# Four raw weight buffers and an earlier xT_hi in the opening of a two-layer macaron kernel, and earlier q masks in its first attention

## The chip, the cores and the metric

The kernel runs on one core of a Trainium2 chip. The metric is device microseconds of one execution. The kernel before was timed three times: 1492.80, 1495.69 and 1497.98 us, median 1495.69.

## The reference

x has 2048 rows of 128 numbers in float32. Two layers run on it, each a "macaron": half a feed-forward layer, an attention, half a feed-forward layer, each on a layer norm of x (F0a, A0, F0b, then F1a, A1, F1b). The change touches F0a and A0.

```python
x = x + 0.5 * _L0_ffn_ref(_layernorm(x), w_gate, W1, b1, W2, b2)      # F0a
x = x + _L0_attn_ref(_layernorm(x), ...)                              # A0
x = x + 0.5 * _L0_ffn_ref(_layernorm(x), w_gate, W1, b1, W2, b2)      # F0b
...
def _L0_ffn_ref(x, w_gate, W1, b1, W2, b2):     # 8 experts, 128 -> 512 -> 128
    gate = softmax(flat_x @ w_gate.T)
    topk_scores, topk_idx = top_k(gate, 2)
    cw = (one_hot(topk_idx, 8) * topk_scores[..., None]).sum(axis=1)
    h = gelu(einsum('td,edh->teh', flat_x, W1) + b1)
    y = einsum('teh,ehd->ted', h, W2) + b2
    return einsum('ted,te->td', y, cw)
```

The attention (16 heads, causal, batches of the 2048 rows as one sequence) makes q and k of 8 numbers a head from low-rank products, half of them rotated, then softmax and values.

## The kernel before, in words

**Precision.** PE works in fp32r. Each operand is kept as an upper part (`_hi`, a copy rounded to fp32r) and a lower one (`_lo`, the rest), and a product is three matmuls, hi by hi, hi by lo, lo by hi (`split3`, L504 to L506). So every activation and every weight is split once: a copy on ACT and a subtraction on DVE or POOL.

**Order.** The program is written by hand, engine by engine, with semaphores. Each engine runs its own list strictly in order. The 2048 rows are four groups of 512 columns. In F0a the loop `f0_pe`, `f0_act`, `f0_dve` runs over the groups, and in a group over eight experts. While group g runs, the next group's prelude (layer norm, transposes, split, logits, routing) is fed in step by step: on DVE the table `F0_FIRST` says for group 0, expert by expert, how many prelude steps follow the first h_lo, the scaling, the second h_lo and the addition; `PE_AT` and `ACT_AT` say the places on PE and ACT. Preludes are generators, and `go_on` takes one step.

**Opening.** SP loads x's first four tiles, then per expert W1 and W2 into one of two raw buffers (`wraw`, two experts), waiting for `w0_done`, which counts the lower halves of weights that POOL has made. Expert e's weights are split into `W0`: the upper halves on ACT for experts 0 to 2 (`f0_split_act`, L747), on POOL for the others (L757), the lower ones always on POOL (`f0_split_pool`, L760). x's other twelve tiles are loaded behind expert 0's weights. ACT's list is: split expert 0, the gate weights' upper part, split expert 1, xT_hi (L496), split expert 2. DVE follows with xT_lo (L500), PE with the logits and then expert 0.

**Group 0 on DVE.** Per expert two h_lo (L829), a scaling (L837) and an addition (L845); between them the statistics of the three later groups at once (L451, L456), twelve steps of the inverse root (`inverse_root`, L411 to L427, tile `nt`), the normalisation of group 1 (xn, L474), its xT_lo, and the routing down to `cwpad` (L566).

**Attention 0.** Four quads of four heads, each with four groups of queries. A planner gives each step a time in blocks and sorts all of them; engines take the steps in that order. `TQ` transposes q on PE (L1319) and copies it to `qn_a` on ACT (L1415); `MASK` makes from `qn_a` four copies `qT_m`, one a head, on POOL (L1532), two in each step; PE multiplies them with k for the row maxima (L1327), DVE takes the maxima (L1457, L1460). `TB`, `qn_b` and `qT_b` are the same for the scores with the maximum taken off, of which ACT makes exponentials (L1434, tiles `prob` and `probx`). `CAUSAL` is POOL's select on the diagonal of those (L1522), which PE's products with the values (L1297) wait for.

Of the kernel before, what the change touches and what calls it, by code (L numbers as in the profile page):

```python
# [19 lines left out]
F32 = mybir.dt.float32  # L20
# [8 lines left out]
P = 128  # L29
C = 128  # L30
# [35 lines left out]
def program(nc, d, out, layers=LAYERS):  # L66
    ctx = ExitStack()
    with ctx:
# [83 lines left out]
        with ExitStack() as s:  # L152
            h = sb("h", [P, CH, GW], F32, s)
            h_hi = sb("h_hi", [P, 8, GW], F32R, s)
            h_lo = sb("h_lo", [P, 8, GW], F32R, s)
            ytmp = sb("ytmp", [P, GW], F32, s)
            acc = sb("acc", [P, GW], F32, s)
            cwb0 = sb("cwb0", [P, 2, CW0, GW], F32, s)
        with ExitStack() as s:
            rp1 = sb("rp1", [P, GT, 2 * HEADS, 4], F32, s)  # L160
            rp2 = sb("rp2", [P, GT, 2 * HEADS, 4], F32, s)
# [67 lines left out]
        consts = sem("consts")  # L229
        w0_loaded = [sem(f"w0_loaded{i}") for i in range(2)]  # L230
        gate_done = sem("gate_done")
# [508 lines left out]

        ACT_SPLITS = 3

        def f0_split_act(act, e):

            act.wait_ge(w0_loaded[e % 2], 32 * (e // 2 + 1))
            for j in range(2):
                nc.scalar.activation(W0[:, e, 2 * j, :], wraw[:, e % 2, j * HID:(j + 1) * HID], ACT.Copy).then_inc(w0_hi_done, 1)  # L747

        def f0_split_pool(pool, e):

            pool.wait_ge(w0_loaded[e % 2], 32 * (e // 2 + 1))
            raws = [wraw[:, e % 2, j * HID:(j + 1) * HID] for j in range(2)]
            if e == 0:
# [56 lines left out]
        def f0_act(act, g, u, first, prelude, weights=None):  # L810
            for e in range(E0):
                for c in range(CH):
                    if (e, c) in ACT_AT[u > 0]:
# [37 lines left out]

        F0_FIRST = ((0, 0, 1, 1), (1, 1, 1, 1), (2, 2, 2, 2), (2, 2, 1, 0), (0, 0, 0, 0), (0, 0, 1, 0), (2, 0, 1, 2), (2, 2, 0, 1))
        PE_AT = ((4, 5, 7), (2, 3, 6))
# [308 lines left out]
        def a0_steps():  # L1162
# [3 lines left out]
            for quad in range(QUADS):  # L1166
# [6 lines left out]
                for g in range(GROUPS):  # L1173
# [4 lines left out]
                    add(build + 1 if quad or g == 3 else (-55, -4.5, 12)[g], "BUILD", g)  # L1178
                    add(start - 10, "TQ", g)
                    add(start - 7 if g else base, "TK", g)  # L1180
                    done = before[g]
                    add(start - 6, "MASK", "TQ", g, 0)
                    add(start - 5, "MASK", "TQ", g, 1)
                    for t in range(GT):
# [769 lines left out]
        def _(sp):  # L1954
            sp.dma_start(x[:, 0:GT, :], x_d[:, 0:GT, :]).then_inc(x0_loaded, 16)
            if "F0a" in layers:
                for e in range(E0):
                    if e == 5:
                        f0_sp_store(sp, 0, 0, 0)
                        f0_sp_spread(sp, 0, 0)  # L1960
                    if e == 6:
                        f0_sp_spread(sp, 0, 1)
                    wait(sp, w0_done, 2 * (e - 1))
                    sp.dma_start(wraw[:, e % 2, 0:HID], W1_d[:, e, :]).then_inc(w0_loaded[e % 2], 16)
                    sp.dma_start(wraw[:, e % 2, HID:2 * HID].rearrange("p (k c) -> p k c", c=C), W2_d[:, e, :, :]).then_inc(w0_loaded[e % 2], 16)
                    if e == 0:
                        sp.dma_start(x[:, GT:, :], x_d[:, GT:, :]).then_inc(x_loaded, 16)
                if "A0" in layers:
                    a0_sp_load(sp)
# [70 lines left out]
        def _(act):  # L2040
# [10 lines left out]
            for name, kind, n, r, u, xs in plan:  # L2051
                if kind in ("F0", "F1"):
                    k = int(kind == "F1")
                    main = f1_act if k else f0_act
                    if not begun(name):
                        ahead = prelude_act(act, n, r, 0, k)
                        if name == "F0a":
                            f0_split_act(act, 1)
                            go_on(ahead)
                            f0_split_act(act, 2)  # L2060
# [123 lines left out]
```

## Time and profile before

| | |
|---|---|
| timed runs | 1492.80, 1495.69, 1497.98 us |
| median | 1495.69 us |
| profiled execution | 1491.53 us, its span 1489.8 us |
| PE busy | 1392.0 us, 93% |
| DVE busy | 1087.9 us, 73% |
| ACT busy | 944.0 us, 63% |
| POOL busy | 428.4 us, 29% |
| mean granted clock of PE | 0.973 |

The shares are means over stages with different limits; which engine paces a stage is read from that stage's own window. The granted clock is a share of PE's full 2.4 GHz; 0.50 is its lower level, 1.2 GHz. A bracket in a timeline row gives the idle time of that engine ahead of the row and what ended it. Rows with x2 or x4 are as many instructions of one kind in a row, and their time is that of all of them.

### The profile page before, as it was taken

The page shows a single profiled execution, that of the slowest core. Times are in us where ns is not written, and L with a number is a line of the kernel's source. Part 1 is how long each engine was busy: PE and PEld are TensorE (multiplying, and loading weights), DVE is VectorE, ACT ScalarE, POOL GpSimd, SP SyncE. Part 2 cuts the span into 40 slices and gives each one's busy share as a digit, 9 for nine tenths or more (in the row PEclk, how much of TensorE's full clock was granted, in tenths as well). Part 3 has the DMA queues.
Part 4 walks back from the last instruction along what each step waited for, and adds up shares of the span by engine and source line. Part 5 has one row for each costly group of instructions (what it writes and reads, how often), then busy time and mean ns, then how long its engine had stood idle before and what let it go on. Part 6 is the DMA issues. An engine that isn't in the chain of part 4 may idle for free. (4 is left out here: it accounts for less than half of the span.)

```text
span 1489.8 us, 21698 instructions
## 1 busy us (share of the span) xinstructions
PE 1392.0 (93%) x7200; PEld 1018.4 (68%) x7200; DVE 1087.9 (73%) x2551; ACT 944.0 (63%) x1637; POOL 428.4 (29%) x538
## 2 busy tenths in 40 slices
PE   6899998799999999999989999899997899989997
PEld 4677886555656555555558887677775688877776
DVE  6665687888877877878327668877787577867765
ACT  5675884356777777767768888755553455455554
POOL 6200001542252351431100001954553100024554
PEclk9899999799999999999999999999998899999999
DMA  5410110000000000000023111122321100022232
GB/s 157 146 43 33 40 58 1 1 0 2 1 1 1 1 1 1 1 1 1 1 86 144 43 44 43 62 88 108 114 103 48 42 15 15 8 87 100 100 114 85
DMA packets 24239, 72.28 MB, mean 49 GB/s; under 512 B 2624, under 2 KB 13120, under 8 KB 19584
## 3 DMA queue, kind: packets, MB, share of 16 engines
q1 hardware_dynamic: 23408, 70.86, 13.9%
q8 instruction: 57, 0.93, 0.3%
q14 instruction: 54, 0.44, 0.1%
q10 hardware_dynamic: 720, 0.04, 0.0%
HBM read 67.35 MB, written 3.54 MB: 48 GB/s over the span
## 5 line engine op out<-in xcount | busy, mean ns | idle before, releaser
L1460 DVE TENSOR_REDUCE mx<-ps 128x1 f32<-128x384 f32 (+2 forms) x384 | 218.2, 601 | 49.2 <-PE ps L1327 48.3
L1327 PE MATMUL ps<-kT_m,qT_m 128*128 128x512 f32 (+3 forms) x640 | 240.5, 407 | 11.4 <-DVE mx L1457 4.0
L818 ACT ACTIVATE h<-ps,b1T 128x512 f32<-128x512 f32 x256 | 166.9, 682 | 81.8 <-PE ps L506 62.7
L1434 ACT ACTIVATE prob<-ps 128x512 f32<-128x512 f32 (+1 forms) x320 | 161.3, 592 | 75.7 <-PE ps L1347 74.7
L829 DVE TENSOR_TENSOR h_lo<-h,h_hi 128x1024 fp32r<-128x1024 f32 x128 | 162.6, 1272 | 59.6 <-ACT h_hi L823 59.6
L1327 PEld LDWEIGHTS ps<-kT_m,qT_m 128*128 128x128 f32 x640 | 120.7, 193 | 97.2 <-DVE mx L1460 40.7
L1457 DVE CUSTOM_DVE_ANT_0 ps<-ps,maskw 128x512 f32<-128x512 f32 (+3 forms) x256 | 155.9, 624 | 32.6 <-PE ps L1327 32.2
L1434 ACT ACTIVATE probx<-ps 128x512 f32<-128x512 f32 (+2 forms) x320 | 138.5, 502 | 53.9 <-PE ps L1347 51.5
L1013 DVE TENSOR_TENSOR hs_lo<-hs,hs_hi 128x512 fp32r<-128x512 f32 x136 | 110.7, 814 | 73.5 <-ACT hs_hi L982 71.7
L982 ACT ACTIVATE hs_hi<-hs 128x512 fp32r<-128x512 f32 x136 | 86.0, 632 | 121.8 <-DVE hs L1040 121.8
L935 POOL TENSOR_TENSOR sgw<-sg,cwb1a 128x512 f32<-128x512 f32 x64 | 84.9, 1328 | 233.1 <-ACT sg L999 222.1
L1347 PE MATMUL ps<-qT_b,xT_hi 128*128 128x512 f32 (+3 forms) x384 | 139.2, 388 | 1.2 <-ACT probx L1434 0.5
L823 ACT ACTIVATE h_hi<-h 128x1024 fp32r<-128x1024 f32 x128 | 136.0, 1062 | 4.1
L504 PE MATMUL ps<-xT_hi,M 128*128 128x512 f32 x272 | 112.4, 413 | 8.4 <-ACT sg L999 8.2
L504 PE MATMUL ps<-h_hi,W 128*128 128x512 f32 x256 | 102.5, 400 | 8.3 <-DVE h_lo L829 8.3
L504 PE MATMUL ps<-xT_hi,W 128*128 128x512 f32 x256 | 109.0, 426 | 0.8 <-DVE x L1485 0.8
L506 PE MATMUL ps<-xT_hi,M 128*128 128x512 f32 x272 | 108.8, 400 | 0.0
L505 PE MATMUL ps<-xT_lo,M 128*128 128x512 f32 x272 | 108.2, 398 | 0.0
L935 POOL TENSOR_TENSOR sgw<-sg,cwb1b 128x512 f32<-128x512 f32 x64 | 88.4, 1385 | 67.7 <-ACT sg L999 65.7
L505 PE MATMUL ps<-xT_lo,W 128*128 128x512 f32 x256 | 103.7, 405 | 0.0
L506 PE MATMUL ps<-xT_hi,W 128*128 128x512 f32 x256 | 103.7, 405 | 0.0
L505 PE MATMUL ps<-h_lo,W 128*128 128x512 f32 x256 | 100.8, 394 | 0.0
(237 smaller groups left out, 3060.9 us busy)
## 6 DMA issues: line engine op xcount, KB each, us to landing
cwb<-cwd SPq DMA_DIRECT2D x32, 512.0 KB, 3.7
cwb1a<-cwd SPq DMA_DIRECT2D x16, 1024.0 KB, 4.7
cwb1b<-cwd SPq DMA_DIRECT2D x16, 1024.0 KB, 4.6
wraw<-in_W SPq DMA_DIRECT2D x16, 256.0 KB, 3.4
m1raw<-in_m SPq DMA_DIRECT2D x1, 3264.0 KB, 13.1
w0d<-W SPq DMA_DIRECT2D x1, 2048.0 KB, 9.8
W<-w0d SPq DMA_DIRECT2D x1, 2048.0 KB, 9.6
tabq<-in_rope SPq DMA_DIRECT2D x8, 256.0 KB, 3.0
```

The lines of the kernel that those rows point to most:

```text
L504: nc.tensor.matmul(o, w_hi, m_hi, start=start, stop=False)
L505: nc.tensor.matmul(o, w_hi, m_lo, start=False, stop=False)
L506: return nc.tensor.matmul(o, w_lo, m_hi, start=False, stop=stop)
L818: nc.scalar.activation(h[:, c, :], ps[:, c, :], ACT.Gelu, bias=b1T[:, e * CH + c:e * CH + c + 1]).then_inc(h_done, 1)
L823: nc.scalar.activation(h_hi[:, slot:slot + 2, :], h[:, c - 1:c + 1, :], ACT.Copy).then_inc(h_hi_done, 1)
L829: nc.vector.tensor_tensor(h_lo[:, slot:slot + 2, :], h[:, 2 * pair:2 * pair + 2, :], h_hi[:, slot:slot + 2, :], ALU.subtract).then_inc(h_l ...
L935: nc.gpsimd.tensor_tensor(sgw[:, j % 2, :], sg[:, (j + 1) % 3, :], cwb1[q % 2][:, j % CW1, :], ALU.mult).then_inc(sgw_done, 1)
L1327: nc.tensor.matmul(o, qT_m[:, g % 2, hd, t * P:(t + 1) * P], kT_m[:, k0:k1], start=True, stop=True).then_inc(mx_ps, 1)
L1347: nc.tensor.matmul(ps[:, a0_s_bank(quad, i), jd * P:], keys, queries[:, jd * P:], start=True, stop=True).then_inc(s0_ps, 1)
L1434: nc.scalar.activation(slots(quad, u, hd, hd + 1)[:, 0, jd * P:], ps[:, a0_s_bank(quad, i), jd * P:], ACT.Exp, scale=SCALE0).then_inc(exp0 ...
L1457: nc.vector.tensor_tensor_reduce(out=ps[:, bank, 0:w], in0=ps[:, bank, 0:w], in1=maskw[:, GW - w:], scale=1.0, scalar=NEG, op0=ALU.add, op ...
L1460: nc.vector.tensor_reduce(out=mx0[:, g % 2, t, hd, c:c + 1], in_=ps[:, bank, 0:w], axis=AX.X, op=ALU.max).then_inc(mx_done, 1)
```

## The change

It has three parts.

1. **Raw buffers and splits.** A second pair of raw buffers, `wraw2`, so that a load waits for the expert four places ahead and no longer for the one two ahead; x's twelve tiles are loaded behind expert 1's weights; the routing weights' store and first spread move behind expert 6's weights on SP, the second spread behind expert 7's. ACT makes the upper halves of expert 3 too, behind expert 0's gelus. On ACT xT_hi comes ahead of the split of expert 1.
2. **`F0_FIRST`.** The steps of the inverse root come later, xT_lo and the routing a little earlier.
3. **Attention 0.** `TQ` is placed 12 blocks ahead of its group's maxima (10 before), in all groups of a quad, and the two steps of q's masks 9 and 8 blocks ahead (6 and 5 before) in all groups but the first.

Lines from L160 on move down by one, from the split on by five to seven: L747 becomes L752, L757 L762, L760 L765, L829 L836, L1522 L1529, L1532 L1539.

```diff
+            wraw2 = sb("wraw2", [P, 2, 2 * HID], F32, s)
...
-        w0_loaded = [sem(f"w0_loaded{i}") for i in range(2)]
+        w0_loaded = [sem(f"w0_loaded{i}") for i in range(4)]
...
-        ACT_SPLITS = 3
+        ACT_SPLITS = 4
+
+        def raw_half(e, j):
+
+            return (wraw, wraw2)[e // 2 % 2][:, e % 2, j * HID:(j + 1) * HID]
 
         def f0_split_act(act, e):
 
-            act.wait_ge(w0_loaded[e % 2], 32 * (e // 2 + 1))
+            act.wait_ge(w0_loaded[e % 4], 32 * (e // 4 + 1))
             for j in range(2):
-                nc.scalar.activation(W0[:, e, 2 * j, :], wraw[:, e % 2, j * HID:(j + 1) * HID], ACT.Copy).then_inc(w0_hi_done, 1)
+                nc.scalar.activation(W0[:, e, 2 * j, :], raw_half(e, j), ACT.Copy).then_inc(w0_hi_done, 1)
...
         def f0_act(act, g, u, first, prelude, weights=None):
             for e in range(E0):
+                if u == 0 and e == 1:
+                    f0_split_act(act, 3)
                 for c in range(CH):
...
-        F0_FIRST = ((0, 0, 1, 1), (1, 1, 1, 1), (2, 2, 2, 2), (2, 2, 1, 0), (0, 0, 0, 0), (0, 0, 1, 0), (2, 0, 1, 2), (2, 2, 0, 1))
+        F0_FIRST = ((0, 0, 1, 1), (1, 1, 1, 1), (0, 0, 1, 1), (2, 2, 2, 2), (1, 1, 1, 0), (1, 0, 0, 0), (2, 0, 3, 3), (1, 0, 0, 1))
...
-                    add(start - 10, "TQ", g)
+                    add(start - 12, "TQ", g)
                     add(start - 7 if g else base, "TK", g)
                     done = before[g]
-                    add(start - 6, "MASK", "TQ", g, 0)
-                    add(start - 5, "MASK", "TQ", g, 1)
+                    add(start - 9 if g else start - 6, "MASK", "TQ", g, 0)
+                    add(start - 8 if g else start - 5, "MASK", "TQ", g, 1)
...
                 for e in range(E0):
-                    if e == 5:
+                    if e == 7:
                         f0_sp_store(sp, 0, 0, 0)
                         f0_sp_spread(sp, 0, 0)
-                    if e == 6:
-                        f0_sp_spread(sp, 0, 1)
-                    wait(sp, w0_done, 2 * (e - 1))
-                    sp.dma_start(wraw[:, e % 2, 0:HID], W1_d[:, e, :]).then_inc(w0_loaded[e % 2], 16)
-                    sp.dma_start(wraw[:, e % 2, HID:2 * HID].rearrange("p (k c) -> p k c", c=C), W2_d[:, e, :, :]).then_inc(w0_loaded[e % 2], 16)
-                    if e == 0:
+                    wait(sp, w0_done, 2 * (e - 3))
+                    sp.dma_start(raw_half(e, 0), W1_d[:, e, :]).then_inc(w0_loaded[e % 4], 16)
+                    sp.dma_start(raw_half(e, 1).rearrange("p (k c) -> p k c", c=C), W2_d[:, e, :, :]).then_inc(w0_loaded[e % 4], 16)
+                    if e == 1:
                         sp.dma_start(x[:, GT:, :], x_d[:, GT:, :]).then_inc(x_loaded, 16)
+                f0_sp_spread(sp, 0, 1)
...
                         if name == "F0a":
+                            go_on(ahead)
                             f0_split_act(act, 1)
-                            go_on(ahead)
                             f0_split_act(act, 2)
```


On ACT, from the gate weights' upper part on (`W` is a weight's upper half made from `wraw`, `h` a gelu). Before:

```order
L2050 ACTIVATE gate_hi<-graw 128x8
L2050 ACTIVATE gate_hi<-graw 128x16
L747 ACTIVATE W<-wraw 128x512 x2
L496 ACTIVATE xT_hi<-ps 128x512
L747 ACTIVATE W<-wraw 128x512 x2
L539 ACTIVATE r_ex<-r_g 128x4x8
L818 ACT_TABLE_LOAD
L818 ACTIVATE h<-ps,b1T 128x512 x2
L823 ACTIVATE h_hi<-h 128x1024
```


With the change:

```order
L2056 ACTIVATE gate_hi<-graw 128x8
L2056 ACTIVATE gate_hi<-graw 128x16
L497 ACTIVATE xT_hi<-ps 128x512
L752 ACTIVATE W<-wraw 128x512 x4
L540 ACTIVATE r_ex<-r_g 128x4x8
L825 ACT_TABLE_LOAD
L825 ACTIVATE h<-ps,b1T 128x512 x2
L830 ACTIVATE h_hi<-h 128x1024
L825 ACTIVATE h<-ps,b1T 128x512 x2
L830 ACTIVATE h_hi<-h 128x1024
L752 ACTIVATE W<-wraw 128x512 x2
```


xT_hi moved ahead of the split of expert 1, and two more halves, expert 3's, stand behind the second `h_hi`.

On DVE in group 0, the part of the list that ends with the normalisation (`nt` is the inverse root, `acc` and `ytmp` sum the experts). Before, from expert 3's first h_lo on:

```order
L829 TENSOR_TENSOR h_lo<-h,h_hi 128x1024
L427 SCALAR_TENSOR_TENSOR nt<-nt 128x12
L421 TENSOR_TENSOR nt<-nt 128x12
L837 SCALAR_TENSOR_TENSOR ytmp<-ps,b2T,cwb 128x512
L424 SCALAR_TENSOR_TENSOR nt<-nt 128x12
L427 SCALAR_TENSOR_TENSOR nt<-nt 128x12
L829 TENSOR_TENSOR h_lo<-h,h_hi 128x1024
L474 TENSOR_SCALAR xn<-x,mv,nt 128x128 x4
```


With the change, from expert 3's second h_lo on:

```order
L836 TENSOR_TENSOR h_lo<-h,h_hi 128x1024
L422 TENSOR_TENSOR nt<-nt 128x12
L425 SCALAR_TENSOR_TENSOR nt<-nt 128x12
L852 TENSOR_TENSOR acc<-acc,ytmp 128x512
L428 SCALAR_TENSOR_TENSOR nt<-nt 128x12
L422 TENSOR_TENSOR nt<-nt 128x12
L836 TENSOR_TENSOR h_lo<-h,h_hi 128x1024
L425 SCALAR_TENSOR_TENSOR nt<-nt 128x12
L844 SCALAR_TENSOR_TENSOR ytmp<-ps,b2T,cwb 128x512
L428 SCALAR_TENSOR_TENSOR nt<-nt 128x12
L836 TENSOR_TENSOR h_lo<-h,h_hi 128x1024
L475 TENSOR_SCALAR xn<-x,mv,nt 128x128 x4
```


`xn` moved from behind expert 3's second h_lo to behind expert 4's second, and where before four steps of `nt` came behind expert 3's first h_lo, with the change six come behind its second.

On POOL in attention 0, quad 0, from the copies of group 1's `qn_b` on. Before:

```order
L1532 TENSOR_SCALAR xT_lo<-qn_b,headmask 128x512 x4
L1522 AFFINE_SELECT prob<-prob 128x4x128
L1532 TENSOR_SCALAR qT_m<-qn_a,headmask 128x512 x4
L1522 AFFINE_SELECT prob<-prob 128x4x128
L1540 TENSOR_SCALAR xT_hi<-kT_m 128x512
L1532 TENSOR_SCALAR qT_b<-qn_b,headmask 128x512 x4
```


With the change:

```order
L1539 TENSOR_SCALAR xT_lo<-qn_b,headmask 128x512 x4
L1539 TENSOR_SCALAR qT_m<-qn_a,headmask 128x512 x4
L1529 AFFINE_SELECT prob<-prob 128x4x128 x2
L1547 TENSOR_SCALAR xT_hi<-kT_m 128x512
L1539 TENSOR_SCALAR qT_b<-qn_b,headmask 128x512 x4
```


The four masks of group 2 (`qT_m`) moved ahead of the first select of `prob`.

## Rows read from the trace of the kernel before

**Rows 1.** Windows: us, busy of PE, PEld, DVE, ACT, POOL, then PEclk, DMA.

```profile
29.30:43.80 14.50, 12.15 (x49) 9.16 (x49) 14.40 (x31) 9.89 (x13) 12.33 (x11) 0.97 0.70 197
...
62.20:69.90 7.70, 7.70 (x25) 6.17 (x26) 1.52 (x3) 5.04 (x6) 0.00 (x0) 0.70 0.00 0
...
363.70:477.70 114.00, 112.51 (x685) 67.84 (x685) 90.56 (x240) 81.88 (x185) 41.77 (x76) 1.00 0.00 1
```

**Rows 2.** Timeline: start us, us, engine, line, operation [idle before <-releaser], the opening.

```profile
9.11 2.51 POOL L760 TENSOR_TENSOR W<-wraw,W 128x512 fp32r<-128x512 f32 x2 [5.57 <-DVE xn L474]
...
9.32 1.11 PE L491 MATMUL ps<-identf,xn 128*128 128x128 f32 x4 [9.32 <-DVE gate_lo L2084]
...
11.43 1.15 ACT L747 ACTIVATE W<-wraw 128x512 fp32r<-128x512 f32 x2 [2.84 <-DMA wraw<-in_W]
...
12.48 0.58 ACT L496 ACTIVATE xT_hi<-ps 128x512 fp32r<-128x512 f32 x1
...
16.42 0.77 PE L504 MATMUL ps<-xT_hi,W 128*128 128x512 f32 x1
...
22.64 1.07 ACT L823 ACTIVATE h_hi<-h 128x1024 fp32r<-128x1024 f32 x1
```

**Rows 3.** Groups of POOL, 22.02 to 46.5: xcount | busy us, mean ns | idle.

```profile
L760 POOL TENSOR_TENSOR W<-wraw,W 128x512 fp32r<-128x512 f32 x9 | 14.8, 1667 | 0.0
...
L757 POOL TENSOR_SCALAR W<-wraw 128x512 fp32r<-128x512 f32 x8 | 5.8, 743 | 4.8 <-DMA wraw<-in_W 4.7
```

**Rows 4.** Timeline of DVE and POOL in group 0 of F0a.

```profile
23.30 4.50 DVE L829 TENSOR_TENSOR h_lo<-h,h_hi 128x1024 fp32r<-128x1024 f32 x2
...
29.27 1.21 DVE L829 TENSOR_TENSOR h_lo<-h,h_hi 128x1024 fp32r<-128x1024 f32 x1
...
42.91 3.02 POOL L760 TENSOR_TENSOR W<-wraw,W 128x512 fp32r<-128x512 f32 x2
...
47.33 0.75 DVE L837 SCALAR_TENSOR_TENSOR ytmp<-ps,b2T,cwb 128x512 f32<-128x512 f32 x1
...
49.42 1.11 DVE L474 TENSOR_SCALAR xn<-x,mv,nt 128x128 f32<-128x128 f32 x4
```

**Rows 5.** Windows of the tile nt alone: us, DVE busy (x), PEclk, DMA.

```profile
35.00:46.50 11.50, 7.84 (x8) 0.85 0.72 165
...
46.50:49.00 2.50, 0.66 (x4) 1.00 0.92 192
```

**Rows 6.** Timeline of PE in group 0 of F0a.

```profile
51.05 0.60 PE L491 MATMUL ps<-identf,xn 128*128 128x128 f32 x4
...
59.79 0.27 PE L504 MATMUL ps<-gate_hi,xT_hi 128*128 128x8 f32 x1 [2.58 <-DVE xT_lo L500]
...
78.02 0.66 PE L573 MATMUL ps<-identf,cwpad 128*128 128x128 f32 x4 [2.34 <-DVE cwpad L566]
```

**Rows 7.** Timeline of POOL, PE and DVE in attention 0, quad 0.

```profile
286.69 0.64 POOL L1522 TENSOR_SCALAR_AFFINE_SELECT prob<-prob 128x512 f32<-128x512 f32 x1 [8.20 <-ACT prob L1434]
...
287.32 2.71 POOL L1532 TENSOR_SCALAR qT_m<-qn_a,headmask 128x512 fp32r<-128x512 f32 x4
...
290.12 0.66 PE L1327 MATMUL ps<-kT_m,qT_m 128*128 128x384 f32 x1 [2.73 <-DVE mx L1457]
...
290.82 1.20 DVE L1460 TENSOR_REDUCE mx<-ps 128x1 f32<-128x384 f32 x2 [1.31 <-PE ps L1327]
...
294.87 1.02 DVE L1460 TENSOR_REDUCE mx<-ps 128x1 f32<-128x384 f32 x2 [0.40 <-PE ps L1327]
```

**Rows 8.** Waits of PE, 300 to 720: us in total, times, longest.

```profile
PE ps L1327 <- ACT qn_a L1415: 1.0, 3, 0.4
```

**Rows 9.** Timeline of POOL and PE in quad 1, group 2.

```profile
421.82 1.37 POOL L1532 TENSOR_SCALAR qT_m<-qn_a,headmask 128x512 fp32r<-128x512 f32 x2
...
422.22 0.83 PE L1297 MATMUL ps<-probx,vq 128*32 128x256 f32 x16
```

More of the change, by code:

```diff
@@ L739, in f0_sp @@
                 f0_sp_spread(sp, u, q)
-        ACT_SPLITS = 3
+        ACT_SPLITS = 4
+        def raw_half(e, j):
+            return (wraw, wraw2)[e // 2 % 2][:, e % 2, j * HID:(j + 1) * HID]
         def f0_split_act(act, e):
-            act.wait_ge(w0_loaded[e % 2], 32 * (e // 2 + 1))
+            act.wait_ge(w0_loaded[e % 4], 32 * (e // 4 + 1))
             for j in range(2):
-                nc.scalar.activation(W0[:, e, 2 * j, :], wraw[:, e % 2, j * HID:(j + 1) * HID], ACT.Copy).then_inc(w0_hi_done, 1)
+                nc.scalar.activation(W0[:, e, 2 * j, :], raw_half(e, j), ACT.Copy).then_inc(w0_hi_done, 1)
         def f0_split_pool(pool, e):
-            pool.wait_ge(w0_loaded[e % 2], 32 * (e // 2 + 1))
-            raws = [wraw[:, e % 2, j * HID:(j + 1) * HID] for j in range(2)]
+            pool.wait_ge(w0_loaded[e % 4], 32 * (e // 4 + 1))
+            raws = [raw_half(e, j) for j in range(2)]
             if e == 0:
```

## The prediction

> **What bounds the kernel now.** I read the busy time of each engine by stretches first, since the change touches two places with different limits. In 29.3 to 43.8 us, inside the first group of the first F0, DVE works 14.40 of 14.50 us and PE 12.15: DVE paces the opening. In attention 0's second quad PE works 112.51 of 114.00 us: PE paces it, and what another engine saves counts there only where PE stood for it [rows 1]. Second came the timeline of the opening, for the order in which data, ACT, POOL and PE take turns [rows 2]; then POOL's and DVE's rows of the same stretch [rows 3 to 5], the places where PE stops [rows 6], and last quad 0 of attention 0 and PE's waits in quads 1 to 3 [rows 7 to 9]. The reader is to see in rows 5 that the same small DVE operations take 0.17 us each when POOL is done and 0.98 on average while POOL splits weights.
>
> **Opening, the start.** PE's transposes of the first x end at 9.32 + 1.11 = 10.43 us. ACT stands 2.84 us for expert 1's weights, splits them at 11.43 and only then makes xT_hi, at 12.48 [rows 2]. With xT_hi ahead of that split it runs at 10.43, 2.05 us sooner. xT_lo, the logits and PE's first expert matmul, at 16.42, follow in an unbroken chain, so that matmul comes at 14.37. Expert 0's lower halves are ready by 9.11 + 2.51 = 11.62 [rows 2], so they don't take the gain back. The splits of experts 1 and 2 come at most the 0.58 us of xT_hi later on ACT, and PE wants expert 1 a whole expert later. On SP's queue x's other 12 tiles come one expert later; their first reader is DVE's statistics behind expert 0's h_lo, after 24 us. That costs nothing; if the load came so late, DVE would take the wait.
>
> **Opening, POOL.** Before, POOL made expert 3's four halves alone. Now it makes the two lower ones and must wait for ACT's upper ones, which stand behind expert 0's gelus: their last h_hi ends at 22.64 + 1.07 = 23.71 [rows 2], by the start 2.05 sooner, at 21.66, and the first upper half 0.6 us later, at 22.2. POOL can be through with expert 2 at 9.11 + 3 x 2.5 = 16.6: it now idles up to 5.6 us there. In exchange its wait of 4.7 us for expert 5's weights [rows 3] goes, since with four buffers that load follows expert 1's split. From 22.2 on it has expert 3's two lower halves, 2.5 us, and of experts 4 to 7 eight lower halves of 1.67 and eight upper ones of 0.74, 19.3 us [rows 3]: the end is near 44.0, before at 42.91 + 3.02 = 45.93 [rows 4]. One wait for another, then. What ACT adds, two halves as at 11.43, 1.15 us, stands ahead of expert 1's gelus, which need a place in h that DVE frees with expert 0's h_lo, up to 27.8 before [rows 4]: hidden; without that cover 1.15 us.
>
> **Opening, DVE.** What decides is when the next group's normalised x (xn) is made, since PE transposes it in the middle of this group: xn ends at 49.42 + 1.11 = 50.53 [rows 4], PE's transposes begin at 51.05 [rows 6]. The change puts xn behind expert 4's second h_lo, where it stood behind expert 3's. From 50.53: the start, -2.05; expert 0's two h_lo, 4.50 us beside POOL, find POOL idle for the first of them, 1.21 when alone [rows 4], so -1.0; of the inverse root's twelve steps eight took 7.84 us beside POOL, 0.98 each, and four 0.66 behind it [rows 5]; moved an expert later, six will meet POOL, -2 x 0.82 = -1.6. Against this, two h_lo, a scaling and an addition come ahead of xn, 2 x 1.21 + 2 x 0.75 = +3.9. And POOL's gap of 4.7 us, in which expert 1's first h_lo took 1.21, is gone: I let three more h_lo meet POOL, at 2.25 - 1.21 = 1.04 each, +3.1 [rows 4]. xn then ends near 52.9, 2.4 later, and PE's transposes with it, which takes back the start and more. After that xT_lo moves ahead of an h_lo, and PE's stop of 2.58 us at the logits goes. The stop of 2.34 us at cwpad stays, as cwpad still stands behind the logits' chain [rows 6]. **Sum of the opening: +2.4 - 2.58 = -0.2.** Bounds: with one h_lo instead of three and four steps instead of six held, -2.1 - 1.6, so -3.9; with all twelve steps held, +6 x 0.82, so +4.7.
>
> The Trainium skill, page "SBUF — State Buffer", section "SBUF: two separate sides", says that of a VectorE operation with two SBUF inputs and a GpSimd one, whichever starts first keeps the shared port pair for its whole length and the other blocks. Rows 5 agree in that the steps grow only beside POOL, but by 0.82 on average; by the rule each of the six steps could wait out one of POOL's halves, 1.26 us by rows 2, and the opening would come to +1.5 or so (by that rule).
>
> **Attention 0, quad 0.** The four masks of q for group 2 now go ahead of the first causal select. Before, that select waited 8.20 us on an idle POOL for ACT's exponentials, until 286.69; the masks, 2.71 us, began at 287.32; PE's score matmul came at 290.12 after 2.73 us of standing, and DVE, which paces this quad, stood 1.31 and 0.40 us for PE [rows 7]. The masks need only qn_a, and POOL has the time in that wait. Behind them are queued the select and what follows it, all of which come later anyway. **-1.7**, DVE's two waits; at most -2.73, PE's whole stop, and 0 if PE's stop was for a bank.
>
> **Attention 0, quads 1 to 3.** The transposes for q move one to three rows ahead on PE, qn_a two exponentials ahead on ACT, and two pairs of masks go between selects. PE's waits for qn_a there are 1.0 us in all [rows 8]: **-1.0**. A pair takes 1.37 us, and PE read behind the last select 0.40 us after its end, at 422.22 [rows 9]; if the pair makes that select wholly late, PE loses 0.97 in each of three quads, +2.9 in all. I take none of it, since PE's products behind the last select are the last of that batch. Bounds -1.4 and +1.9.
>
> **Sum**: -0.2 - 1.7 - 1.0 = -2.9. Against the profiled execution, 1491.53 us, that is 1488.6. That execution lies 4.16 us under the median of the three timed runs, 1495.69, so for a median I forecast **1492.8**.
>
> **The rivals.** *The start survives* (B): xn is not what PE waits for, as fewer steps meet POOL; then 2.05 us stay with the forecast's rest, 1490.7, and by the bound of -3.9 it is 1489.1. For it: POOL ends up to 2 us sooner. Against it: DVE has no slack in rows 1. *The attention's order is hidden* (C): in rows 7 PE stands, but its stop is put down to DVE's maxima, and what PE gets sooner may end at the same maxima: 1495.5. *POOL runs later* (D), the slower one: POOL is held by ACT's split of expert 3, and its halves, which have no gap any more, also wait for DVE. If it ends after 48.5 us instead of 44 to 46, all twelve steps (+4.9) and two more h_lo (+2.1) meet it, PE stands at the transposes, and its clock falls as it did after the stop at the logits, where it was granted 0.70 over 7.70 us, 2.3 us lost [rows 1]: -0.2 + 4.9 + 2.1 + 2.3 - 2.7 = +6.4, 1502.1. Against it: the sum of POOL's rows, and expert 5's weights that are there in time. The skill's lock speaks for D, as by it DVE's h_lo holds POOL as much as POOL holds DVE.
>
> **How the numbers follow.** Forecast 0.44, B 0.26, C 0.20, D 0.10. About 0.3%, 4.5 us, is what a measurement here can tell from no change: faster is below 1491.2, slower above 1500.2. Of the forecast's share 0.09 is faster, of B 0.21, of C 0.02; of D 0.06 is slower, of C 0.01. That makes 0.32, 0.61 and 0.07. The terms are independent: downwards 3.7, 1.0 and 0.4 with 2.6 for the spread of three runs (1492.80 to 1497.98), as squares 4.7; upwards 4.9, 1.7 and 2.9 with 2.6, 6.5. With room for B's lower end: 1487.5 to 1499.5.
>
> **What would show it.** xT_hi at 10.4 and PE's first expert matmul near 14.4. POOL idle from 17 to 22 and done at 44 to 46 (D if after 48.5). xn at 52 to 53 and no stop at the logits. Group 2's masks ahead of the select and no stop of PE near 288. PE's waits for qn_a gone in quads 1 to 3. I am wrong if PE's stop at cwpad, which at 78.02 ended this group, ends below 76 or above 80 us, or if the quads behind quad 0 get longer.

## The result, and the profile after

The changed kernel takes **1483.79 us** (median of seven runs, 1482.85 to 1487.23), the kernel before, timed seven times beside it, 1495.48. The ratio is 0.9933, with a 95% interval of 0.991 to 0.9955: faster, by about 10 us. I had predicted 1492.8 and a range from 1487.5: the sign that I gave 0.32 came, and the time lies 3.7 us under the range.

The profiled execution of the changed kernel took 1482.85 us (span 1481.1), 8.67 less than that of before. Its opening, as the timeline shows it (columns as in [rows 2]):

```profile
9.35 0.31 ACT L2056 ACTIVATE gate_hi<-graw 128x8 fp32r<-128x8 f32 x2 [1.94 <-DMA ebias<-in_ebias]
...
11.72 0.60 ACT L497 ACTIVATE xT_hi<-ps 128x512 fp32r<-128x512 f32 x1 [2.06 <-PE ps L492]
...
12.98 4.96 POOL L765 TENSOR_TENSOR W<-wraw,W 128x512 fp32r<-128x512 f32 x4 [1.33 <-ACT W L752]
...
15.67 0.77 PE L505 MATMUL ps<-xT_hi,W 128*128 128x512 f32 x1
...
22.25 2.35 DVE L836 TENSOR_TENSOR h_lo<-h,h_hi 128x1024 fp32r<-128x1024 f32 x2
23.62 3.39 POOL L765 TENSOR_TENSOR W<-wraw,W 128x512 fp32r<-128x512 f32 x2 [5.68 <-ACT W L752]
26.97 2.19 POOL L762 TENSOR_SCALAR W<-wraw 128x512 fp32r<-128x512 f32 x2
...
40.99 2.54 POOL L765 TENSOR_TENSOR W<-wraw,W 128x512 fp32r<-128x512 f32 x2
...
45.72 2.99 POOL L765 TENSOR_TENSOR W<-wraw,W 128x512 fp32r<-128x512 f32 x2
...
51.76 1.10 DVE L475 TENSOR_SCALAR xn<-x,mv,nt 128x128 f32<-128x128 f32 x4
52.92 1.11 PE L492 MATMUL ps<-identf,xn 128*128 128x128 f32 x4 [6.51 <-DVE xn L475]
...
61.56 0.17 PE L505 MATMUL ps<-gate_hi,xT_hi 128*128 128x8 f32 x1
...
76.80 0.66 PE L574 MATMUL ps<-identf,cwpad 128*128 128x128 f32 x4 [2.03 <-DVE cwpad L567]
```

To be seen: xT_hi is ahead of the split, but at 11.72, as ACT stood 1.94 us for a constant (ebias). PE's first expert matmul comes at 15.67, where it came at 16.42 [rows 2]. POOL idles from 12.98 + 4.96 = 17.9 to 23.6, so that expert 0's two h_lo took 2.35 us and not 4.50, and it ends at 48.7, before at 45.9 [rows 4]. xn ends at 52.86, and PE stands 6.51 us for it; the stop at the logits is gone, the one at cwpad is there, and that matmul ends at 77.46, where it ended at 78.68 [rows 6]. So the opening gave 1.2 us in this pair of executions.

Windows of the same trace (columns as in [rows 1]), and then of the tile nt alone (columns as in [rows 5]):

```profile
48.40:58.60 10.20, 5.68 (x16) 4.63 (x17) 5.23 (x12) 3.23 (x5) 0.31 (x1) 0.50 0.83 303
62.00:70.00 8.00, 8.00 (x39) 6.36 (x38) 4.52 (x7) 5.78 (x7) 0.00 (x0) 1.00 0.00 0
```

```profile
35.00:46.50 11.50, 6.87 (x9) 1.00 0.44 89
46.50:49.00 2.50, 2.21 (x2) 0.87 0.01 3
```

PE runs at the lower level of its clock, 1.2 GHz, around the stop for xn and no more at 62 to 70, where it was granted 0.70 [rows 1]. The two windows of nt hold ten of the twelve steps (one lies across 46.5 and is counted in both): 9.08 us, 0.91 each, where eight had met POOL at 0.98 [rows 5].

In attention 0, quad 0, POOL and DVE (timeline), one row of DVE's timeline of the kernel before, and of PE's waits from 300 to 720 us the one for q that is left:

```profile
281.09 2.70 POOL L1539 TENSOR_SCALAR qT_m<-qn_a,headmask 128x512 fp32r<-128x512 f32 x4 [4.32 <-ACT qn_a L1422]
...
284.83 0.64 POOL L1529 TENSOR_SCALAR_AFFINE_SELECT prob<-prob 128x512 f32<-128x512 f32 x1 [1.04 <-ACT prob L1441]
...
287.88 1.01 DVE L1467 TENSOR_REDUCE mx<-ps 128x1 f32<-128x384 f32 x2
...
293.60 1.02 DVE L1467 TENSOR_REDUCE mx<-ps 128x1 f32<-128x384 f32 x2
```

```profile
297.69 1.02 DVE L1460 TENSOR_REDUCE mx<-ps 128x1 f32<-128x384 f32 x2
```

```profile
PE ps L1334 <- ACT qn_b L1432: 2.6, 3, 1.0
```

The four masks stand ahead of the select, which now waits 1.04 us and not 8.20 [rows 7], and PE has no stop behind them. I count from the quad's first maximum on L1460 (L1467 now), which lies at 272.41 before and at 271.20 now. Group 2's first maximum on that line (290.82 [rows 7], now 287.88) comes 16.7 us behind it, before 18.4: 1.7 us sooner. The one at 297.69, now 293.60, comes 22.4 us behind it, before 25.3: 2.9 us sooner. The 1.2 us between the two go with PE's clock. Windows of the kernel before, and then of the changed one (columns as in [rows 1]):

```profile
288.67:295.50 6.83, 5.38 (x18) 5.08 (x19) 4.90 (x14) 2.90 (x7) 2.74 (x6) 0.50 0.01 2
```

```profile
285.80:292.60 6.80, 6.28 (x24) 3.46 (x24) 6.77 (x21) 3.12 (x9) 2.76 (x5) 1.00 0.00 1
```

Before, PE was granted 0.50 for 6.83 us around its stop of 2.73 us; now there is no stop, and it is granted 1.00. The runs below part the two. With the old order of this attention the stretch between those two maxima takes 6.87 us in the three traces that have 6.83 us at 0.50 there, 6.31 to 6.36 in the four that have 3.41, and 5.73 in e1_open, which has the same stop of PE and no such stretch; with the new order it takes 5.72 in all nine.

The waits for qn_a [rows 8] are gone; PE waits for qn_b instead, 2.6 us in all. On the same line the three stages from quad 1's first maximum to the last one took 116.0, 116.7 and 100.7 us before and 115.4, 116.2 and 100.4 now.

These parts sum to -1.2 - 2.9 - 1.4 = -5.5 of the 8.67. The rest lies in stages that the change doesn't touch, in pieces of about 1 us where PE's clock was lower before. And 8.67 is still less than what the medians show. This is what the experiments had to explain.

### The profile page after: what moved, and what is told of

Same layout as the page of the kernel before. It is cut to its first block and busy times, and to the rows that moved or that the text cites. A ratio compares the mean times of both kernels' runs of the same rounds, so it can differ in the third digit from the quotient of the medians.

```text
span 1481.1 us, 21699 instructions
## 1 busy us (share of the span) xinstructions
PE 1381.1 (93%) x7200; PEld 1009.1 (68%) x7200; DVE 1087.7 (73%) x2551; ACT 943.1 (64%) x1639; POOL 429.6 (29%) x536
## 5 line engine op out<-in xcount | busy, mean ns | idle before, releaser
L1467 DVE TENSOR_REDUCE mx<-ps 128x1 f32<-128x384 f32 (+2 forms) x384 | 218.0, 601 | 46.9 <-PE ps L1334 46.3
L836 DVE TENSOR_TENSOR h_lo<-h,h_hi 128x1024 fp32r<-128x1024 f32 x128 | 161.5, 1264 | 59.8 <-ACT h_hi L830 59.6
L506 PE MATMUL ps<-xT_lo,W 128*128 128x512 f32 x256 | 103.9, 406 | 0.0
L506 PE MATMUL ps<-h_lo,W 128*128 128x512 f32 x256 | 100.7, 393 | 0.0
```

The lines of the kernel that those rows point to most:

```text
L506: nc.tensor.matmul(o, w_hi, m_lo, start=False, stop=False)
L836: nc.vector.tensor_tensor(h_lo[:, slot:slot + 2, :], h[:, 2 * pair:2 * pair + 2, :], h_hi[:, slot:slot + 2, :], ALU.subtract).then_inc(h_l ...
L1467: nc.vector.tensor_reduce(out=mx0[:, g % 2, t, hd, c:c + 1], in_=ps[:, bank, 0:w], axis=AX.X, op=ALU.max).then_inc(mx_done, 1)
```

## The experiments

Fifteen runs, each timed in five rounds (6 to 12 executions) beside the kernel before on the same chip. The runs e1 to e4, e5 to e8, e9 to e12 and e13 to e15 each have their own series of the kernel before, on three chips in all, with medians of 1492.5 to 1492.9; runs of different groups are compared by their ratios. None leaves work out; the last three add some. The table gives the median, the ratio to the kernel before with its interval, and of the profiled execution the start of group 1's first gelu, the time from there to group 2's first gelu (a stretch of F0a in which the change moves nothing), and where in it a stretch of granted clock 0.50 begins that lasts 13.65 us.

| kernel | us | ratio | group 1 at | to group 2 | 0.50 from |
|---|---|---|---|---|---|
| before (the trace predicted from) | 1495.48 | 1 | 79.4 | 62.5 | none |
| after | 1483.79 | 0.9933 [0.991, 0.9955] | 78.2 | 62.5 | none |
| e1_open | 1487.18 | 0.9952 [0.9931, 0.9974] | 77.9 | 62.5 | none |
| e2_attn | 1489.15 | 0.9975 [0.9953, 0.9997] | 78.8 | 69.8 | 105.3 |
| e3_same | 1493.55 | 0.9999 [0.998, 1.0018] | 78.7 | 68.6 | 103.9 |
| e4_attn_q0 | 1490.97 | 0.9977 [0.9957, 0.9997] | 78.3 | 68.6 | 103.9 |
| e5_table | 1494.36 | 0.9999 [0.9974, 1.0024] | 77.3 | 70.0 | 104.2 |
| e6_buffers | 1490.23 | 0.9986 [0.9965, 1.0007] | 78.4 | 62.5 | none |
| e7_small_later | 1493.67 | 0.9997 [0.9978, 1.0015] | 77.6 | 67.5 | 130.1 |
| e8_early_stats | 1479.12 | 0.9886 [0.9855, 0.9917] | 67.5 | 68.6 | 92.9 |
| e9_xt_first | 1490.64 | 0.9976 [0.995, 1.0003] | 76.2 | 62.5 | none |
| e10_logits_early | 1492.11 | 0.9982 [0.996, 1.0004] | 80.8 | 63.9 | none |
| e11_both | 1476.52 | 0.9886 [0.9853, 0.9918] | 67.5 | 62.5 | none |
| e12_after | 1485.21 | 0.9944 [0.992, 0.9967] | 76.5 | 62.5 | none |
| e13_late4 | 1486.94 | 0.9972 [0.9944, 1.0001] | 77.8 | 63.0 | none |
| e14_late8 | 1489.49 | 0.9972 [0.9948, 0.9995] | 79.0 | 69.7 | 105.3 |
| e15_late12 | 1494.02 | 1.0011 [0.9985, 1.0036] | 80.1 | 63.0 | none |

### Which part gives the gain

e1_open is the change without its attention part; e2_attn has that part alone, e4_attn_q0 only in quad 0:

```diff
-                    add(start - 10, "TQ", g)
+                    add(start - 10 if quad else start - 12, "TQ", g)
...
-                    add(start - 6, "MASK", "TQ", g, 0)
-                    add(start - 5, "MASK", "TQ", g, 1)
+                    add(start - 9 if g and not quad else start - 6, "MASK", "TQ", g, 0)
+                    add(start - 8 if g and not quad else start - 5, "MASK", "TQ", g, 1)
```

e3_same is the kernel before, unchanged, for a second trace of it.

> The opening alone (four raw buffers, expert 3 split on ACT, xT_hi first, the new table of DVE's steps), attention 0 as before. Theory 1, each part gives what the two traces show in its own stage and the rest is chance of the clock: group 1 of F0a starts 1.2 us earlier than before, nothing more behind it, median 1 to 2 us under the kernel before. Theory 2, the opening carries more than one pair of traces shows (the kernel before has a wide spread, 1490 to 1500): median 4 us or more under before, and a narrower spread. Rival, the prediction's own -0.2: within 1 us.

> Attention 0's earlier q masks alone, opening as before. Theory 1: -2.9 us in quad 0 and -1.4 in quads 1 to 3, so a median 4 to 5 us under before. Theory 2 (the opening carries it): 3 us or less under before. The prediction's terms were -1.7 and -1.0, 2.7 in all.

> The kernel before, unchanged. Its trace shows how far a stage that nobody touched differs from one execution to the next. Theory 1: F0a to attention 0 within 0.5 us of the first trace, while F0b to the second attention differ by 1 to 4 us in either direction, in steps of the stretches in which PE is granted the lower clock. Theory 3, the stages behind attention 0 always take the same time and the 3 us that they gave are the change's own: each within 0.3 us. Times: ratio to before 1.000.

> Attention 0's earlier q masks in quad 0 only. Theory 1: quad 0 gives 2.9 us by itself, quads 1 to 3 stay as before, median 3 us under before. Rival: most of quad 0's gain comes with the later quads' order, or is a matter of the clock's phase: under 1.7 us.

The opening alone gives -7.2 us (interval -10.3 to -3.9), the attention alone -3.7 (-7.0 to -0.4); the two ratios multiplied make 0.9927, the whole change 0.9933 and 0.9944. Quad 0 alone gives -3.4 (-6.4 to -0.4), which the times can't tell from the whole attention. In the traces its stage, up to the maximum named above, is 22.3 us long in e4_attn_q0 and 22.4 in e2_attn, and the later quads, shorter in e2_attn, are in e4_attn_q0 as they were in the kernel before. So the attention was undersized a little, and the opening, which I had put at -0.2, is where the prediction failed.

The unchanged kernel's second trace shows a reason. Its profiled execution took 1499.58 us, 8 more than the one that I had read, and 6.1 of them lie between the first gelus of groups 1 and 2. Windows of this trace (columns as in [rows 1]):

```profile
100.90:103.82 2.92, 2.92 (x22) 2.46 (x20) 2.66 (x5) 0.76 (x2) 0.00 (x0) 1.00 0.04 8
103.94:117.59 13.65, 13.65 (x39) 10.27 (x40) 1.23 (x1) 6.97 (x8) 0.00 (x0) 0.50 0.00 0
117.59:121.00 3.41, 3.41 (x21) 2.51 (x19) 2.58 (x4) 1.37 (x2) 0.00 (x0) 1.00 0.36 105
```

and of the changed kernel's:

```profile
103.94:117.59 13.65, 13.65 (x74) 10.29 (x72) 5.31 (x8) 10.43 (x13) 0.00 (x0) 1.00 0.12 38
```

In the same 13.65 us PE ran 39 matmuls at 0.50 and 74 at full clock. It was busy all the time, 2.92 of 2.92 us ahead of the fall too. What it did there, e3_same's timeline of PE:

```profile
100.92 0.17 PE L504 MATMUL ps<-gate_hi,xT_hi 128*128 128x8 f32 x1
...
102.07 0.25 PE L506 MATMUL ps<-gate_hi,xT_lo 128*128 128x8 f32 x1
...
102.73 0.40 PE L506 MATMUL ps<-xT_hi,W 128*128 128x512 f32 x1
103.06 0.61 PE L1075 MATMUL ps<-a0up,a0raw 64*128 64x12 f32 x4
103.53 0.36 PE L1078 MATMUL ps<-a0up,a0raw 64*128 64x8 f32 x2
103.82 0.71 PE L504 MATMUL ps<-xT_hi,W 128*128 128x512 f32 x1
104.33 0.63 PE L505 MATMUL ps<-xT_lo,W 128*128 128x512 f32 x1
...
117.45 0.46 PE L506 MATMUL ps<-h_hi,W 128*128 128x512 f32 x1
117.75 0.39 PE L504 MATMUL ps<-xT_hi,W 128*128 128x512 f32 x1
```

Twelve logits products of 8 columns, one set of three wide ones, then attention 0's weight products of 12 and 8 columns; from there a wide matmul takes 0.63 us and not 0.40, until 117.6. The Trainium skill, page "TensorE: Matmul & The Clock Gate", section "HAM oscillation — how this bites in real kernels", ties such falls to PE's idle time between groups of matmuls. Here a fall comes without any, so the measurement decides: small products, without a stop, were ahead of it. They are not enough for it, as the trace of before has the same products in the same order and no fall.

The fall is in the traces of e2_attn, e3_same and e4_attn_q0, and not in that of before, which I predicted from; it is in neither of the two with the new opening, after and e1_open. So the question was whether the new opening keeps it away, and by which of its parts.

### Which part of the opening

e5_table has only the new `F0_FIRST`; e6_buffers all of the opening but that; e7_small_later, on the kernel before, makes the small attention products in experts 5 to 7 and not 4 to 7; e8_early_stats takes the changed kernel and makes the statistics and the inverse root in group 0's first expert, before POOL comes back, with xn in the second:

```diff
-                    if e >= 4:
-                        go_on(weights)
+                    if e >= 5:
+                        go_on(weights, 1 + (e == 7))
```

```diff
-        F0_FIRST = ((0, 0, 1, 1), (1, 1, 1, 1), (0, 0, 1, 1), (2, 2, 2, 2), (1, 1, 1, 0), (1, 0, 0, 0), (2, 0, 3, 3), (1, 0, 0, 1))
-        PE_AT = ((4, 5, 7), (2, 3, 6))
-        ACT_AT = (((5, 0), (6, 2)), ((3, 0), (4, 2)))
+        F0_FIRST = ((0, 0, 0, 1), (0, 0, 0, 0), (0, 0, 0, 1), (0, 0, 0, 2), (0, 0, 0, 1), (2, 2, 1, 1), (0, 0, 0, 1), (0, 0, 0, 0))
+        PE_AT = ((2, 3, 6), (2, 3, 6))
+        ACT_AT = (((3, 0), (4, 2)), ((3, 0), (4, 2)))
...
+                            go_on(opening)
+                            go_on(preludes[0], 3)
+                            go_on(opening, 9)
+                            go_on(preludes[0], 15)
```

> Only the new table of DVE's steps (F0_FIRST) on the kernel before. The opening alone gave 7 us (0.9952), and its two traces have no stretch of granted clock 0.50 in group 1 between 100 and 120 us, while three of four traces with the old opening have one of 13.65 us there. Theory 2a, the table does it, by where PE's long stop in group 0 lies (6.5 us at the transposes instead of stops at the logits): PE's stop at the transposes appears, no low clock in group 1, 5 us or more under before. Theory 2b, it is the buffers and ACT's order, or the moment at which group 1's logits come: within 2 us of before, low clock in group 1 in about half of the executions.

> The new opening (four raw buffers, expert 3 split on ACT, xT_hi first) with the old table F0_FIRST. Theory 2a: the gain goes, within 2 us of before, executions in two clusters some 6 us apart. Theory 2b: 5 us or more under before, one cluster.

> The kernel before with attention 0's weight products (48 of 8 to 12 columns, L1075 and L1078) moved in group 1 of F0a from experts 4 to 7 to experts 5 to 7, so that they no longer follow the logits' small products at once. Theory: the fall of the clock at 104 us needs both behind each other; then no stretch of 0.50 begins within 3 us of group 1's logits, the two clusters become one, and the median is 3 us under before. Rival: the logits alone do it, or the small products do it wherever they stand: as before, or the stretch begins an expert later.

> The changed kernel with the statistics of x's later tiles and all twelve steps of the inverse root made by DVE ahead of expert 0's h_lo, while it waits for the logits and for cwpad's transposes and POOL waits for ACT's split; group 1's xn behind expert 0, its transposes, logits and routing at the places of the later groups; the routing weights' third and fourth spread ahead of the store of W0. Theory (DVE's steps beside POOL set xn, and xn is what PE stands for, 6.5 us): each of the twelve steps takes 0.17 us, the stop at the transposes goes, group 1 starts 5 to 9 us earlier than in the changed kernel (78.2), and the median is 4 us or more under it. Rival: POOL's splitting meets h_lo instead and PE stands for h_lo as long: group 1 within 2 us of 78.2.

The table alone gives nothing, and its trace has the fall. The buffers alone have no fall in theirs, but their ratio does not differ from 1 for certain. In e7_small_later the fall moved with the small products, to 130.1, and cost 5.0 us. e8_early_stats is faster than the change (0.9886 against 0.9933 and, below, 0.9944), and its trace shows the opening that the change could have had. DVE and POOL in its timeline, then the window of its fall:

```profile
21.70 0.17 DVE L428 SCALAR_TENSOR_TENSOR nt<-nt 128x12 f32<-128x12 f32 x1
...
26.59 3.74 DVE L475 TENSOR_SCALAR xn<-x,mv,nt 128x128 f32<-128x128 f32 x4
...
44.11 3.96 POOL L765 TENSOR_TENSOR W<-wraw,W 128x512 fp32r<-128x512 f32 x2
```

```profile
92.88:106.53 13.65, 13.65 (x39) 10.22 (x39) 1.23 (x1) 6.97 (x8) 0.00 (x0) 0.50 0.00 0
```

The twelve steps take 0.17 us each, as POOL idles there; xn now meets POOL, 3.74 us for what took 1.10, but ends at 30.3 and not at 52.9, and PE has no stop at its transposes. Group 1 begins at 67.5, 10.7 us sooner than in the change's trace. Of that 6.1 us are lost to a fall at 92.9: 13.65 us at 0.50 again, behind the logits and the first weight products, at 89.7 to 92.7.

### Moving the small products, and the opening's smallest part

e9_xt_first is the kernel before with xT_hi ahead of the split of expert 1, nothing else. e10_logits_early is the kernel before with group 2's prelude one expert earlier in group 1, so that its logits stand farther from the weight products; e11_both is e8_early_stats with that; e12_after is the changed kernel again.

```diff
-                if e in PE_AT[u > 0]:
+                if e in (PE_AT[u > 0] if u != 1 else (1, 2, 6)):
...
-                    if (e, c) in ACT_AT[u > 0]:
+                    if (e, c) in (ACT_AT[u > 0] if u != 1 else ((2, 0), (3, 2))):
```

> Only xT_hi ahead of the split of expert 1 on ACT, on the kernel before. Theory: PE's first expert matmul up to 2 us earlier (before at 15.9 to 16.9), and, as DVE's steps beside POOL set xn, at most 1 us of it at group 1's start (before 78.3 to 79.4); median within 2 us of before. Rival: the start passes through, group 1 at 76.5 to 77.5 and the median 2 us under before.

> The kernel before with the transposes, logits and routing for group 2 one expert earlier in group 1 of F0a, so that a whole expert of full products stands between the logits' products of eight columns and attention 0's weight products. Theory: the fall of the clock needs small products close behind each other (with the weight products later it came at 130 instead of 104 us, where they stood in pairs); then no stretch of 0.50 lies in group 1, group 1 takes 62.5 us or less in the trace, the upper cluster of times goes and the median is 2 to 4 us under before. Rival: the weight products alone do it: a stretch of 13.65 us begins after 104 us, median as before.

> The changed kernel with the early statistics (as in e8_early_stats) and with group 2's logits one expert earlier in group 1 (as in e10_logits_early). Theory: the start of group 1 at 67.5 as with the early statistics alone, no stretch of 0.50 in group 1, median 2 to 4 us under 1479. Rival: the fall comes anyway, median 1479.

> The changed kernel once more, for a second trace and the share of executions with the fall of the clock in group 1. Theory 2c, the fall comes by chance in every version and the changed kernel's seven executions were lucky: a second cluster 6 us above 1483.8 appears in a third to a half of the executions. Theory 2b, the new opening avoids it: none or one of them above 1488.

With xT_hi alone moved, group 1 began at 76.2, 3.2 us earlier than in the trace predicted from, and the trace had no fall; its ratio, 0.9976, leaves no change just possible. With the logits apart, neither e10_logits_early nor e11_both had one, as the kernel before had none in one of its two traces. e11_both has the lowest median of all: 1476.52 us, its six times within 1475.36 to 1477.93, where e8_early_stats had four of six from 1479.0 to 1479.8 and two at 1474.7 and 1475.4; against the runs beside each, the ratios of the two are the same. e10_logits_early's ratio does not differ from 1 for certain. e12_after took 1482.66 to 1486.3 in eleven of twelve executions and 1492.66 in one. The kernel before, timed 29 times beside it, has a gap instead: 16 times up to 1492.58 and 13 from 1496.01 on. A fall of 6 us in some executions could do that, in nearly half of them before and rarely after. But in its three other series, of 33, 29 and 29 times, the kernel before has no such gap, and e10_logits_early's profiled execution, 1496.41 us, is one of its longest without a fall in this stage: a long time alone doesn't show one.

What all stretches of lower clock cost together can be estimated without traces, as the mean granted clock of each execution is on record. In the 33 executions of the kernel before beside e1_open, 0.001 less of it goes with 1.07 us more (correlation -0.92). The mean clock is 0.9717 there and 0.9757 in e1_open, which makes 4.3 us of the 5.7 by which e1_open's mean time is lower, and leaves 1.4. For e12_after it makes 4.8 of 9.1 us and leaves 4.3. This is an estimate, and it doesn't say in which stage the clock was lower.

e12_after's timeline also mends a step of the prediction:

```profile
8.34 0.31 ACT L2056 ACTIVATE gate_hi<-graw 128x8 fp32r<-128x8 f32 x2 [0.98 <-DMA ebias<-in_ebias]
...
10.47 0.60 ACT L497 ACTIVATE xT_hi<-ps 128x512 fp32r<-128x512 f32 x1 [1.81 <-PE ps L492]
```

Here the same constant landed a microsecond sooner, and xT_hi stands where I had put it, at 10.4. The wait for it differs by execution: with the old opening ACT stood between 0 (before) and 2.40 us (e10_logits_early) at this place, with the new one between 0 (e13_late4) and 2.07 (e6_buffers).

### Is it the moment, or the opening's parts?

Two readings were left, theories 4 and 5 of the expectations: the fall depends on when the small products come, and the opening only shifts that (4); or the new buffers, or the long stop of PE in group 0, keep it away (5). e13_late4, e14_late8 and e15_late12 keep all of the change and add 4, 8 or 12 statistics, 0.2 us each, ahead of cwpad in group 0's last expert; their results are read by nobody.

```diff
+                for k in range(4 if u == 0 and e == 7 else 0):
+                    nc.vector.bn_stats(bst[:, 4 + k, :], x[:, 4 + k:5 + k, :])
```

> The changed kernel with 4 surplus statistics (0.2 us each, their results are overwritten later) on DVE ahead of cwpad in group 0, so that group 1 starts 0.8 us later. Theory 4, the moment at which group 1's small products come decides about the fall of the clock: at one of the three shifts most executions have it, 6 us more, and at the others few. Theory 5, PE's long stop in group 0 or the buffers decide: all three shifts have as few as the changed kernel, and the median is 1485 plus at most the shift, 0.8 us.

> As e13_late4 with 8 surplus statistics, 1.6 us later. Theory 4: the share of executions with the fall differs from that of the two other shifts. Theory 5: median 1485 plus at most 1.6 us, no upper cluster.

> As e13_late4 with 12 surplus statistics, 2.4 us later. Theory 4: the share of executions with the fall differs from that of the two other shifts. Theory 5: median 1485 plus at most 2.4 us, no upper cluster.

Against e12_after group 1 begins 1.3, 2.6 and 3.6 us later, and by the ratios (0.9972, 0.9972 and 1.0011 against 0.9944) the times are 4, 4 and 10 us higher. Only e15_late12's interval lies clear of e12_after's, so that more than the delay is sure for that one alone. By the estimate from the recorded clocks, made as above within each group, 4.3, 3.0, 2.0 and 0.8 us of the gain are left at an equal clock in e12_after and these three: that part goes with the delay, and the rest of the loss with the clock. e14_late8's times form two bunches, six from 1483.5 to 1488.1 and six from 1490.8 to 1492.4, and its profiled execution, 1492.0 us, is of the upper one and has the fall, with all the new opening in place (window, columns as in [rows 1]):

```profile
105.00:118.70 13.70, 13.70 (x42) 10.39 (x42) 1.58 (x4) 7.28 (x9) 0.00 (x0) 0.51 0.00 0
```

e15_late12's profiled execution, 1488.33 us, is one of its shortest and has none; seven of its twelve took 1493.9 to 1497.2. So the new buffers and PE's long stop in group 0 don't keep the fall away by themselves. That the moment does is the reading left, and it isn't shown: the added steps also lengthen PE's stop at cwpad, 2.03 us in e12_after, to 2.80, 3.58 and 4.34, and no run delays the changed kernel's group 1 without that. The rule of the moment stays open, too: group 1's start doesn't order the traces (a fall with 77.3 in e5_table, none with 79.4 in the trace of before). The Trainium skill, page "TensorE: Matmul & The Clock Gate", section "What's actually happening", says that the monitor behind this clock doesn't start anew with a kernel, so that the point of change differs between executions; the two bunches of one kernel's times agree with that, and no run here shows the monitor itself.

## Why the prediction was wrong, step by step

**"Against the profiled execution ... that execution lies 4.16 us under the median ... so for a median I forecast 1492.8."** This is the step that failed: it puts the change's effect on PE's clock at nothing, and the opening's -0.2 lacks the same term. I took the 4.16 us for spread and carried it over to the changed kernel whole. A stretch of PE's clock is enough for such a difference: the execution that I read had no fall in group 1, and the unchanged kernel's next trace did, for 6.1 us. (That the three timed runs had one isn't on record.) A change that moves the share of such executions moves the median, and I had given the clock no term but in rival D. The runs showed in its place: the opening alone -7.2, with a mean granted clock of 0.9757 where the kernel before has 0.9717, which by the estimate above is 4.3 of the 5.7 us between the mean times.

**The opening, -0.2**: measured -7.2 (-10.3 to -3.9). What the traces bear out of it: group 1 earlier, by 1.4 us on the mean of six traces with the old opening (77.6 to 80.8) and three with the new (76.5 to 78.2); the fall, in about 13 of 29 executions before and 1 of 12 after, 2.2 us at 6.1 each; and F1b, below, 1.6 on the mean. That makes 5.2, inside the interval. The shares are read from bunches of one series of times, with two traces of each kernel behind them, so that 2.2 is an estimate.

- *The start, -2.05*: right in e12_after (xT_hi at 10.47), only -0.75 in the first trace, as a constant's DMA landed late there; that wait had no term in the sum.
- *POOL ends at 44 to 46*: it ended at 48.7. The idle stretch came as forecast, 5.68 us, but 1.4 later (23.6, not 22.2). The term that was off is the upper half of 0.74 us: two took 2.19 (26.97), 1.1 each, which on eight makes 2.9. D's threshold of 48.5 was passed and D didn't come.
- *xn near 52.9*: 52.86, by luck. Ten of the inverse root's steps met POOL and not six, so that all twelve took 9.4 us where the terms come to 6.9; h_lo met POOL less than supposed, with -2.15 for expert 0's pair (put at -1.0) and about +1.1 for the later ones (put at +3.1). *No stop at the logits, cwpad's stays*: both so, 2.03 us. But PE stood 6.51 us at the transposes, and its clock fell there; that stop I had not counted. The group still ended 1.2 us earlier: the stop at the logits was gone, and the clock at 62 to 70 was 1.00 where it had been 0.70 [rows 1]. In e12_after the stop at cwpad ended at 75.7, below the 76 that I had named as a sign of being wrong.
- *The lock*: the Trainium skill's rule, page "SBUF — State Buffer", section "SBUF: two separate sides", would have made the opening +1.5 by my sum, which set a wait of 1.26 us against a whole step of 0.98; against the growth of 0.82 it is +2.4. By it each step waits out one of POOL's halves, 1.27 us in the row at 40.99; nt's ten steps beside POOL took 0.91 on average. So the trace agrees with the rule as a ceiling, and not with it as a price for every step.

**Attention 0, quad 0, -1.7**: measured -2.9. Up to group 2's first maximum it is 1.7: DVE's wait of 1.31, gone as foreseen, and 0.4 that I had not counted. DVE's second wait, 0.40, lies in the other 1.2. Those are the lower clock around PE's stop, which came in seven of the eight traces with the stop and in none without it, and had no term. **Quads 1 to 3, -1.0**: -1.4 against the first trace, and the waits for qn_a went as foreseen; a pair of masks that makes a select late was not seen. The attention alone measured -3.7 (-7.0 to -0.4), 1 us more than the -2.7 predicted.

**The rivals.** B's claim, that the start survives, came true in e9_xt_first and e12_after, but not for B's reason: in the changed kernel more steps met POOL, not fewer, and PE stood 6.51 us for xn. C is out by e2_attn. D's chain came in part (POOL done at 48.7, ten steps beside it, PE's stop at the transposes, the clock at 0.50), but not its cost, and the sign is the other one.

**What stays open.** Two of F1b's stages, 1200 us later, together take 82.7 to 82.8 us in all nine traces with the new buffers. In the eight with the old ones they take 85.0 five times, 83.7, 83.5 (before) and, in e4_attn_q0, 82.4: so the buffers alone don't make them short. PE's stop of 2.34 us there is the same, and behind it the clock is another. Before (PE's timeline, then the window behind it):

```profile
1361.06 0.77 PE L504 MATMUL ps<-xT_hi,M 128*128 128x512 f32 x1 [2.34 <-ACT sg L999]
```

```profile
1361.00:1364.00 3.00, 2.94 (x7) 2.42 (x8) 3.00 (x9) 1.23 (x2) 1.30 (x1) 0.52 0.25 71
```

After, the same two:

```profile
1353.37 0.47 PE L505 MATMUL ps<-xT_hi,M 128*128 128x512 f32 x1 [2.34 <-ACT sg L1006]
```

```profile
1353.00:1357.00 4.00, 3.62 (x17) 2.79 (x18) 3.76 (x9) 1.55 (x4) 1.31 (x1) 1.00 0.35 127
```

Why the clock stays up there in some executions was not tried.

## What to carry to other kernels

Before a prediction is set against one profiled execution, compare that execution's time with the median and ask which stretch of lower clock it has or lacks; a few microseconds of difference in a steady kernel are a candidate for that, and a change elsewhere can move them. Small products close together on PE are a place where its clock can fall: moving them apart in group 1 was followed by no fall in both traces where it was done, which is no proof, as one of the unchanged kernel's two traces has none either. A short stop of PE can cost more than its length: the one in quad 0 came with 6.83 us of lower clock, 1.2 us beside the 1.7. And a chain of small steps on DVE belongs where POOL idles: with the inverse root in the first expert, and the normalisation and what follows it moved up behind it, group 1 began 10.7 us sooner.

## What the runs showed of the hardware that I had not expected

PE's clock fell to 1.2 GHz without any stop of PE: in e3_same at 103.94, behind twelve products of 8 columns and six of 12 and 8, with PE busy 2.92 of 2.92 us ahead, and for 13.65 us, in which wide matmuls ran; the price was 6.1 us. The same products in the same kernel passed at full clock in another execution. The same stop of 2.34 us was followed by 0.52 in one execution and by 1.00 in another. A DMA on ACT's queue landed late enough to hold gate_hi 1.94 us in one execution of the changed kernel and 0.98 in another. A stop of PE of 2.4 to 2.7 us in quad 0 came with 6.83 us of the lower clock in three traces, 3.41 in four and none in one.
